# Another order of items on every engine in a two-pass attention and recurrence kernel

## What was changed

Both tables are replaced: in pass A a few items of TensorE move by one unit; in pass B the lists of all five engines change. Shapes, buffers, offsets and all code that the items call stay.

```diff
--- before.py
+++ after.py
@@ -92,12 +92,12 @@
 
 TABLES = {
     "A": {
-        "PE": {0: "lat x", 2: "p3.2 p3.3 x m1", 4: "x", 5: "y3 q0 x", 6: "x", 7: "yT0 p0.0 x yT1 x", 8: "kv x",
-               9: "x", 10: "o0 o1", 12: "x p0.1", 13: "v0 x", 15: "p0.2 p0.3 v1 x q1", 18: "p1.0 x x sT0 sT1",
-               20: "x p1.1 m2 x a0 x g0 x a1", 21: "x", 22: "x g1 x h0 x a2 x x g2 m3 x p1.2 p1.3",
-               23: "x x a3", 24: "x g3", 25: "x a4 x x", 27: "g4 x", 28: "y0 x a5 g5 p2.0", 29: "m0", 31: "x",
-               32: "xT0 x", 33: "p2.1", 34: "xT1 x", 36: "x", 37: "p2.2 p2.3 x h1", 39: "x x p3.0 x",
-               41: "y1 x", 42: "y2 p3.1 x", 43: "x"},
+        "PE": {0: "lat x", 2: "p3.2 p3.3 x m1", 3: "x", 4: "y3", 5: "q0 x", 6: "x", 7: "yT0 p0.0 x yT1 x",
+               8: "kv x", 9: "x", 10: "o0 o1", 12: "x p0.1", 13: "v0 x", 15: "p0.2 p0.3 v1 x q1",
+               18: "p1.0 x x sT0 sT1", 20: "x p1.1 m2 x a0 x g0 x a1", 21: "x",
+               22: "x g1 x h0 x a2 x x g2 m3 x p1.2 p1.3", 23: "x x a3", 24: "x", 25: "x g3 a4 x x",
+               27: "g4 x", 28: "y0 x a5 g5 p2.0", 29: "m0", 31: "x", 32: "xT0 x", 33: "p2.1", 34: "xT1 x",
+               36: "x", 37: "p2.2 p2.3 x h1", 39: "x x p3.0", 40: "x", 41: "y1 x", 42: "y2 p3.1 x", 43: "x"},
         "ACT": {0: "lat", 2: "n3 m1", 4: "q0", 6: "yT0", 7: "yT1", 8: "kv q0+", 9: "kv+", 12: "v0",
                14: "n0 v1", 16: "q1", 18: "sT0 sT1 m2 g0", 21: "g1 h0 m3 g2", 23: "n1", 24: "q1+ g3", 26: "g4",
                28: "g5", 29: "m0", 32: "xT0", 34: "s0 xT1", 35: "n2", 39: "h1"},
@@ -109,22 +109,23 @@
                26: "d3", 29: "st1", 32: "d0", 35: "wq1", 38: "st2", 41: "hst"},
     },
     "B": {
-        "PE": {1: "x", 2: "p3.2 p3.3 x", 4: "x y3 q0 x k0 x x", 5: "yT0 x", 6: "yT1 p0.0 x m1", 7: "x",
-               8: "o0 x", 9: "o1", 10: "x q1 x v0 p0.1", 11: "k1 sT0 p0.2 p0.3 x x m2", 14: "sT1 x v1 a0",
-               15: "x g0", 17: "x x a1 x x g1", 18: "x", 19: "a2 x g2 x x", 20: "y0 a3 x",
-               21: "g3 x p1.0 x m3 a4 g4 x x", 23: "h0 x", 24: "x p1.1 p1.2 p1.3 x a5 x x", 27: "g5 x",
-               29: "p2.0", 30: "x", 31: "m0 x", 32: "y1", 34: "p2.1 p2.2 p2.3 x", 36: "x h1 x", 37: "xT0",
-               39: "x p3.0 x", 40: "x", 42: "y2 xT1", 43: "p3.1 x"},
-        "ACT": {2: "n3 q0 k0", 3: "yT0", 4: "q0+ yT1", 6: "m1", 8: "k0+", 9: "q1", 11: "v0 k1 sT0 m2 sT1",
-               13: "t0", 14: "n0", 15: "v1", 17: "g0", 18: "g1 t1 q1+ g2 g3 m3", 20: "k1+ g4", 22: "n1",
-               27: "g5", 28: "h0", 33: "m0 s0", 36: "n2", 37: "h1 xT0", 42: "xT1"},
-        "DVE": {1: "y3", 3: "q0", 4: "k0", 5: "yT0", 6: "yT1", 7: "m1", 8: "po0", 9: "po1 po2",
-               10: "q1 po3 po4", 11: "k1 sT0", 12: "m2 sT1", 22: "y0 lx0 lx1", 25: "c0", 26: "m3", 30: "lx2",
-               32: "lx3", 34: "c1 y1", 36: "m0", 38: "lx4 s1", 40: "xT0", 42: "y2 xT1"},
-        "POOL": {4: "q0+ b0", 7: "b1 k0+", 9: "por", 10: "w3 r0 r1", 17: "q1+", 18: "w0 k1+", 21: "lxr",
-               31: "w1", 35: "w2"},
-        "SP": {0: "hload", 2: "st3", 4: "wq0", 7: "d1", 9: "wk0", 12: "load", 14: "store", 17: "d2", 19: "st0",
-               22: "x2st", 24: "wq1", 26: "st1", 29: "res", 31: "d3", 34: "wk1", 36: "st2", 39: "d0", 41: "hst"},
+        "PE": {0: "q0 x", 1: "p3.2 p3.3 x m1", 2: "x", 3: "y3 x k0", 4: "x", 5: "yT0 x", 6: "yT1",
+               7: "x p0.0 x o0 o1 x x v0 q1", 8: "x x v1 k1 x", 9: "p0.1", 10: "x sT0 sT1", 11: "p0.2 p0.3 x",
+               13: "x a0", 14: "x x g0 x x a1 x", 15: "x g1", 16: "a2", 17: "x x", 18: "g2 a3", 19: "m2",
+               20: "x", 21: "g3 p1.0 p1.1 x m3 a4 x", 22: "g4 x y0 x", 24: "x", 25: "p1.2 p1.3", 26: "x x",
+               27: "a5", 29: "x", 30: "p2.0", 31: "x x g5", 32: "x", 34: "y1 x p2.1 p2.2 p2.3",
+               36: "m0 x x h0", 37: "x", 38: "xT0 h1", 40: "x", 41: "x p3.0 xT1 y2", 42: "x", 43: "p3.1 x"},
+        "ACT": {0: "q0", 1: "n3 m1", 2: "q0+", 3: "k0 yT0", 5: "yT1 k0+ v0", 6: "q1", 8: "q1+ v1 k1",
+               10: "sT0 sT1", 12: "g0 t0 k1+", 15: "g1", 16: "n0", 17: "g2", 18: "m2 t1 g3 m3", 22: "g4",
+               24: "n1", 31: "g5", 33: "n2 m0", 35: "h0", 38: "xT0", 39: "h1 s0", 40: "xT1"},
+        "DVE": {0: "q0", 1: "m1", 2: "y3", 3: "k0", 4: "yT0", 5: "yT1", 7: "po0 po1", 9: "po2 q1",
+               11: "po3 po4 k1", 13: "sT0 sT1", 23: "c0 m2 lx0", 25: "m3", 31: "lx1", 32: "lx2", 33: "y0",
+               34: "lx3", 36: "y1 lx4 m0", 38: "c1", 39: "xT0", 41: "s1 xT1 y2"},
+        "POOL": {3: "q0+ w3 k0+", 6: "b0 por", 14: "q1+ b1 k1+", 18: "r0", 22: "r1", 29: "lxr w0", 31: "w1",
+               38: "w2"},
+        "SP": {0: "hload", 2: "d1", 4: "st3", 7: "wq0", 9: "wk0", 12: "load", 14: "store", 17: "st0",
+               19: "res", 22: "wk1", 24: "d2", 26: "st1", 29: "wq1", 31: "d3", 34: "x2st", 36: "st2", 39: "d0",
+               41: "hst"},
     },
 }
```

## What the kernel has to compute

```python
def attn(x):                      # A: one k/v head shared by 16 q heads; B: 16 k/v heads
    q, k, v = ...                 # A: by way of a latent of 128 channels
    att = einsum('bthd,bshd->bhts', q, k) / 4.0
    att = softmax(where(causal, att, -inf))
    return einsum('bhts,bshd->bthd', att, v).reshape(B, T, C) @ Wo
def ffn(x):
    for xt in x:                  # scan over the 32 batches
        f, i = sigmoid(xt @ wf.T + c @ uf.T + bf), sigmoid(xt @ wi.T + c @ ui.T + bi)
        g = tanh(xt @ wc.T + c @ uc.T + bc)
        c = f * c + i * g
    return tanh(x @ wo.T + c @ uo.T + bo)   # the final c, for all of x
x = x + attn_A(layernorm(x)); x = x + ffn(layernorm(x))
x = x + attn_B(layernorm(x)); x = x + ffn(layernorm(x))
```

## Where the time went without the edit

| what | value |
|---|---|
| median of 3 runs | 4421.33 us (4418.53 to 4421.95) |
| profiled execution | 4419.06 us, span 4417.3 us |
| TensorE (PE) busy | 4122.6 us, 93% |
| VectorE (DVE) busy | 3459.9 us, 78% |
| ScalarE (ACT) busy | 2504.5 us, 57% |
| GpSimd (POOL) busy | 1778.3 us, 40% |
| the chain that ended last, by engine | PE 84%, issue 6%, ACT 4%, POOL 3%, DVE 2%, DMA 1% |
| PE busy, granted clock, 600 to 900 us (pass A) | 298.74 of 300 us, 1.00 |
| PE busy, granted clock, 2500 to 3000 us (pass B) | 493.40 of 500 us, 1.00 |

### Its profile

How to read it: one execution, slowest core, us unless ns; L and a number is a source line. 1 busy time by engine, 2 the same in 40 slices (tenths; PEclk the granted TensorE clock), 3 DMA queues, 4 the chain that set the end, 5 groups by cost and what they waited for, 6 DMA issues and landing times.

```text
span 4417.3 us, 112536 instructions
## 1 busy us (share of the span) xinstructions
PE 4122.6 (93%) x29072; PEld 2674.5 (61%) x29072; DVE 3459.9 (78%) x11788; ACT 2504.5 (57%) x5027; POOL 1778.3 (40%) x3727
## 2 busy tenths in 40 slices
PE   5999999999999999996899999999999999999960
PEld 2566666666666666655466666666666666666540
DVE  6888888888888888873677878878877877877737
ACT  3566556665566656662455655655665665665532
POOL 3343333333333333331344444444444444444318
PEclk7999999999999999997799999999999999999985
DMA  3222222222222222221444444444444444444329
GB/s 97 78 84 77 79 78 85 84 76 80 77 85 85 76 80 77 86 70 42 124 122 119 120 121 119 120 121 120 122 120 118 120 121 118 119 123 119 86 103 378
DMA packets 357851, 467.07 MB, mean 106 GB/s; under 512 B 54272, under 2 KB 306688, under 8 KB 357760
## 3 DMA queue, kind: packets, MB, share of 16 engines
q1 hardware_dynamic: 357760, 466.02, 36.3%
HBM read 286.00 MB, written 177.73 MB: 105 GB/s over the span
## 4 chain that ended last, share of the span: by engine, by line
PE 84%; issue 6%; ACT 4%; POOL 3%; DVE 2%; DMA 1%; SPq 0%; ACTq 0%; POOLq 0%; DVEq 0%
PE ps_w L969 39%; PE ps_y L1062 14%; PE ps_max L1035 13%; PE ps_exp L1047 11%; PE ps_w L985 6%; ACT probs L682 2%; POOL ks L615 1%; POOL qs L615 1%; PE ps_w L1087 1%; DVE ps_max L820 1%; POOL probs L541 1%; ACT y_raw L687 0%; ACT xT_h L632 0%; PE ps_w L1020 0%; DMA scratch<-parts 0%
## 5 line engine op out<-in xcount | busy, mean ns | idle before, releaser
L820 DVE CUSTOM_DVE_ANT_0 ps_max<-ps_max,neg_mask 128x512 f32<-128x512 f32 (+3 forms) x4096 | 1934.9, 511 | 582.1 <-PE ps_max L1035 570.8
L682 ACT ACTIVATE probs<-ps_exp 128x512 f32<-128x512 f32 (+1 forms) x2816 | 1454.0, 558 | 530.7 <-PE ps_exp L1047 460.7
L541 POOL TENSOR_SCALAR_AFFINE_SELECT probs<-probs 128x128 f32<-128x128 f32 (+2 forms) x2816 | 1009.3, 369 | 1632.7 <-ACT probs L682 1610.3
L1035 PE MATMUL ps_max<-ks,qs 96*128 96x512 bf16 (+3 forms) x4096 | 987.4, 307 | 45.9 <-DVE row_max L820 30.9
L1047 PE MATMUL ps_exp<-qs,ks 98*128 98x512 bf16 (+3 forms) x4096 | 899.1, 302 | 5.7 <-ACT probs L682 2.7
L1062 PE MATMUL ps_y<-probs,v_sb 128*32 128x512 f32 (+3 forms) x8192 | 702.7, 443 | 30.4 <-POOL probs L541 30.0
L1035 PEld LDWEIGHTS ps_max<-ks,qs 96*128 96x128 bf16 x4096 | 330.4, 98 | 568.9 <-DVE row_max L820 288.1
L820 DVE DVE_READ_ACCUMULATOR2_ANT row_max<- 128x1 f32 x4096 | 572.8, 140 | 0.0
L1047 PEld LDWEIGHTS ps_exp<-qs,ks 98*128 98x128 bf16 x4096 | 360.1, 98 | 324.1 <-ACT probs L682 109.9
L694 ACT ACTIVATE gate<-ps_w,col 128x512 f32<-128x512 f32 x384 | 263.3, 686 | 499.6 <-PE ps_w L969 499.6
L549 POOL TENSOR_TENSOR parts<-rest,parts 128x512 bf16<-128x512 f32 x224 | 266.3, 1189 | 322.1 <-ACT parts L649 322.1
(11 more groups left out here) (111 smaller groups left out, 6562.1 us busy)
## 6 DMA issues: line engine op xcount, KB each, us to landing
scratch<-parts SPq DMA_DIRECT2D x576, 128.0 KB
qs<-scratch SPq DMA_DIRECT2D x256, 192.0 KB, 3.0
qs<-scratch SPq DMA_DIRECT2D x256, 128.0 KB, 3.1
x_dram<-x_new SPq DMA_DIRECT2D x64, 512.0 KB, 3.7
ks<-scratch SPq DMA_DIRECT2D x128, 192.0 KB, 3.5
x_in<-x SPq DMA_DIRECT2D x32, 512.0 KB, 3.8
qs<-scratch SPq DMA_DIRECT2D x256, 64.0 KB, 3.0
x_res<-x SPq DMA_DIRECT2D x32, 512.0 KB, 3.9
```

The lines of the kernel that those rows point to most:

```text
L541: pool.affine_select(out=pr, in_=pr, compare_op=ALU.is_ge, fill=0.0, base=0, pattern=[[0, k], [1, P]], channel_multiplier=-1).then_inc(S[" ...
L682: act.activation(probs[:, P_AT[u], 0:used], ps_exp[:, E_AT[u], 0:used], ACT.Exp)\
L820: ins = dve.tensor_tensor_reduce(out=bank, in0=bank, in1=neg_mask[:, T - width:T], scale=1.0, scalar=LOWEST, op0=ALU.add, op1=ALU.max, acc ...
L1035: ins = pe.matmul(bank, qs[0:ROWS, 4 * g + j, qb * P:(qb + 1) * P], ks[0:ROWS, 4 * g if ph.shared else 4 * g + j, 0:width], start=True, st ...
```

## On the chip

Change in run time: -0.88%.

The changed kernel took 4381.91 us (median of 4 runs, 4381.32 to 4383.93) against 4421.64 us for the kernel before in the same comparison: a ratio of 0.9912, 95% interval 0.9895 to 0.9929, or 39.7 us less (by the interval 31 to 46 us). The profiled execution took 4381.32 us with a span of 4379.5 us, 37.8 us shorter than the span before.

A forecast was written before the change was run, and what follows sets the result against it. TensorE was taken to bound both passes; 2.8 us covered plus up to 1 us, less 1 to 2 us of new waits, gave about 1.8 us a batch, 56 us over some 31 batches: 4421 to 4365 us, range 4290 to 4445.

The forecast's parts named there:

- TensorE bounds the kernel and pass A stays as it is: Both passes: TensorE is almost never empty in steady stages; pass A, with few items moved by one unit, changes by zero.
- The largest hole of a batch is 4.4 us, of which g5 and h0 cover 2.8 and the state copy up to 1 more: Pass B, between last products of group 2 and first of group 3: 4.4 us, 2.8 covered, up to 1 more.
- The tighter early part costs 1 to 2 us a batch: Early part of a pass-B batch: q0 moved to unit 0 and seven maxima packed together bring 1 to 2 us new waits.
- The way to the other side: Pass B: early part costs 5 us against 3.8 saved, kernel about 4460 us; chance of slower by over 0.2%: 0.28.
- Net 1.8 us over 31 batches, 56 us: Pass B: late savings less early waits give about 1.8 us a batch over some 31 batches, 4421 to 4365 us.

## Afterwards

### Why the kernel became faster, and where the prediction was off

The kernel became 39.7 us faster, 37.8 us in the profiled pair, and that has two parts of like size. About 20 us are steady: a batch of pass B takes 65.33 us instead of 66.03, over 31 batches, and nearly all of that is idle time of TensorE, 0.82 us a batch before and 0.23 after. The main cause of this part, as far as the runs show one, is work of TensorE (gate product g5, output h0) placed where it had stood empty 0.71 us a batch for the last exponentials, between the last products of group 2 and the first of group 3 (the late hole). The other part, 18.5 us, is won where pass B starts (12.7 us) and ends (5.8 us); pass A lost 1.0 us.

- *TensorE bounds the kernel and pass A stays as it is.* Right for the profiled pair: a batch of pass A took 61.25 us before and after, and the 1.0 us is less than pass A varied between profiles with the same order. Its last store came between 2024.5 and 2032.6 us in four kernels with the new order and between 2029.7 and 2032.2 us in seven with the old, so a gain of a few us there isn't excluded.
- *The largest hole of a batch is 4.4 us, of which g5 and h0 cover 2.8 and the state copy up to 1 more.* The place was right and the size wrong; this is the step that failed. The 4.4 us are what the chain of waits puts down to ScalarE and GpSimd. A chain names one engine at a time; during 3.7 of these 4.4 us the timeline has TensorE at work on h1, xT0 and score blocks that it would have had to do in any case, where the prediction saw h1 alone. Only 0.71 us a batch stood empty, and that closed in full. That was to be seen in the busy times: with TensorE busy for 493.4 of 500 us, the idle time that an order could give back was 1.3% of the steady part.
- *The tighter early part costs 1 to 2 us a batch.* Wrong in size too: the new wait is 0.23 us of idle TensorE a batch, ahead of yT0. The chain shows 1.5 us over ScalarE and VectorE there, and again TensorE worked through most of it. The way to the other side, 5 us of new waits and a slower kernel, is out with it.
- *Net 1.8 us over 31 batches, 56 us.* It was 0.70 us, 20 us in all, 2.6 times too much. The prediction had no term for the start and end of pass B. That their 18.5 us brought the total near it, 4365 us forecast and 4381.9 measured, was luck.

What causes the steady part was tested from both sides. Moving h0 (1.41 us of TensorE work) alone into the late hole of the old order closed the hole and gave 0.31 us a batch; moving the state copy alone out of it gave 0.18. Taking h0 and g5 out of the late part in the new order cost 2.3 us a batch, 1.2 us of it in three waits that came back where the two had stood. So work placed into the wait for the last exponentials closes the idle place. It isn't shown that this makes the whole 0.70: with g5, h0 and the state copy late in the old order a batch took 69.2 us, and VectorE then waited 3.0 us a batch for g5's gate; with the state sum moved too it took 67.7 us, and VectorE waited 3.6 us a batch for the transpose y1. In these trials g5 could not go late without the lists around it. The 0.4 us between h0 alone and the full change stay open; only 0.1 of them is idle time of TensorE (0.32 against 0.23 us a batch), the rest is in what counts as busy.

A part of these costs isn't seen as idle time. With h0 and g5 put back the profile has TensorE busy for 1466.9 of 1500 us, 66.1 us of each 67.6 us batch, against 65.1 us in the changed kernel, with the same matmuls and the granted clock at 1.00 in both. So about 1 us a batch that isn't more work lies inside what counts as busy; that it is short waits is likely, but no run shows it. The Trainium skill, "Perfetto Trace Analysis", section "Summary: the profiler window per engine type", says that the end reported for a TensorE instruction is an estimate. The trace agrees in so far as the same work shows up with 1 us more of busy time.

The start of pass B follows from the order of its first steps. In six kernels with the old order there it took 174.6 to 177.6 us from the last store of pass A to the first of pass B, and in four with the new order 161.9 to 163.5. Two kernels had one more step written out ahead of the loop, and with it the same pause of VectorE in each batch of pass B; both had the new order in the steady steps, one of them the old order in pass A and in the first and last steps of pass B. They differ by 24.3 us, of which the profiles put 12.8 us in the start and 5.8 us in the end. One cause is named for the start: in the old order GpSimd did two sums of 1.23 us each ahead of the last part of k, twice before the stage was full. With these sums alone moved behind it the start took 168.4 us, which is 7.8 of the 12.7 us; the batches behind gave 2.5 us back, and the median of the whole kernel fell by 1 us only, within its noise. The other 5 us of the start were not taken apart. A part of the end goes with g5 and h0: from the last store but one to the end of the span it took 231.4 us before and 225.7 us changed, 229.1 us with g5, h0 and the state copy late in the old order, and 230.7 us with g5 and h0 put back in the new.

### What to carry to other kernels

Before a hole in the chain of waits is priced, read the bounding engine's own timeline in that stretch: idle time of that engine is what a filler can give back, here 0.71 us where the chain showed 4.4. A filler helps only if what it feeds stands late as well on the other engines, or an in-order list stops elsewhere: with g5, h0 and the state copy moved late, and the state sum that needs g5 left where it was, a batch went from 66.0 to 69.2 us. Price the first and last steps of a software pipeline by themselves: with 32 batches they gave nearly as much as the steady part.

### What the runs showed of the hardware

- Writing out one more step of the loop, with the same order of work, cost 68 us (4381.9 to 4449.8). VectorE paused some 2.3 us once a batch of pass B (48.5 us in 21 pauses over 1500 us), waiting for nothing that the profile shows, and the page counts 193 instead of 53 packets on one of the instruction queues. A batch went from 65.3 to 68.2 us. What VectorE waited for isn't shown, nor whether the old order with the same step written out would pause.
- In the changed kernel with g5, h0, the state copy and the state sum put back early, TensorE stood empty for 2.4 us of one stretch of 5 us. Its granted clock was 0.79 in that stretch and 0.53, close to the lower level of 1.2 GHz, in the next 5 us though it was busy again; it was back at 1.00 (2.4 GHz) in the 5 us behind that. There a hole that grew was paid twice.
